# A graph network kernel: node table split among the first sorting steps, second table loaded in portions, attention one-hot with contiguous columns

## The chip, the core and the metric

The kernel runs on one core of one Trainium2 chip (trn2). The metric is the device time of one execution in microseconds, lower is better. Engines: PE is TensorE (its weight loads are listed apart as PEld), DVE VectorE, ACT ScalarE, POOL GpSimd, SP SyncE, which issues most of the transfers.

## What is computed

3125 nodes with 256 features, 53125 edges (`src`, `dst`), ordered by destination. Two residual blocks, cut to what matters:

```python
h = relu(layernorm(x))                       # block 1: two graph convolutions
h = graph_conv(h, gw1, gb1)                  # rows scaled by out_deg**-0.5, summed over the edges by dst,
h = relu(graph_conv(relu(h), gw2, gb2))      # scaled by in_deg**-0.5, times W, plus b
x = x + h
h = relu(layernorm(x))                       # block 2: attention
xn = layernorm(h) * gamma + beta
for W, a_src, a_dst, heads in two_layers:    # 4 heads of 64, and 8 heads of 32
    g = xn @ W
    e = leaky_relu((g*a_src)[src] + (g*a_dst)[dst])     # also one self loop per node
    a = softmax of e over the edges of each dst
    out = segment_sum(g[src] * a, dst) + b
x = x + h + elu(concat(out1, out2)) @ Wu + bu
```

## The kernel before

The kernel has four stages, each a block of instructions per engine, with a change of block between them at which all engines meet.

**First stage** (`phase_a`, L191 to L684). The edge lists are read, one-hots of them (`count`, 17 pieces, L486) are multiplied on TensorE for degrees and block sizes, and between the pieces the node table `x_all` (125 partitions x 25 blocks x 256) is normalized, passed through ReLU and multiplied by the first weight matrix. `ST0` pieces are counted ahead of the statistics of `x_all`. Then VectorE works out a plan (`plan`, L347): which 2304 edges make up each sorting step, which node block a step belongs to, and how many steps there are (`niter_i`). SP writes the plan to DRAM and reads it back into `step_i` and `plan_i` (L418 to L424). ScalarE and VectorE split each of the 25 blocks of `x_all`, scaled by `sout`, into three bf16 parts that sum to the fp32 value: `split` and `rest` on VectorE (L531, L536), two activations on ScalarE (L623). Two blocks are split ahead of the plan, six between its two halves (L561), 17 behind it (L583). The parts are the table `G[0]`, which the first convolution multiplies.

**First convolution** (`gcn1_*`, L908 to L1059, run by L1178 to L1220). One step per node block, 25 steps, software-pipelined: POOL's `prepare` works four steps ahead of the sums, VectorE's `sort_hot` and `sort_rank` three, `sort_place` two, `hots` one; TensorE sorts edges into slots by one-hot products (`ranks`, `places`), builds 25 adjacency tiles (`build`, L810), and multiplies each with the three parts of `G[0]` (`sums`, L829). The order of work on each engine is written out by hand, and semaphores alone tie the engines. A step's result is split into three parts again and stored to `parts_d` (L1059). The slots of each step are stored to `slots_d` for the second convolution. `run` (L795) unrolls the first steps, loops over four steps at a time, and adds a tail.

**Between the convolutions** SP waits for the last store, loads all of `parts_d` into `G[1]` with ten transfers (L1182), and loads the slots of the first two steps (L1191). The second convolution's block begins on VectorE with the one-hots of step 0 and then the products of the attention weights with the attention vectors, written to `wcat` (L1233 to L1246); TensorE waits for these ahead of its first sums (L1252).

**Second convolution** (`gcn2_*`): as the first, without sorting, with `G[1]`; then the layer norms and the projections for attention, stored to `table3` and `side_d`.

**Attention** (`phase_c`, L1262 on). 25 steps of 2304 edges, 18 tiles of 128 edges in two groups of nine. POOL gathers the source rows of each tile from `table3` by an indirect transfer (L1770) into a ring of five groups. VectorE writes a one-hot of the edges' destinations, `hotb` (`edge_hot`, L1353), two steps ahead; TensorE transposes its 18 tiles in three groups of six (`turn_hot`, L1546) through one PSUM bank, from which ScalarE copies them (`hot_out`) to `hotT`; ScalarE also casts `hotb` to fp32 (`hot_f32`, L1667). TensorE's order in a step is in `gat_tensor` (L1621): sums of weighted rows, `turn_last`, `turn_back`, denominators (which free a ring group), `to_nodes`, `to_edges`, `out_project`, with the three `turn_hot` near the end.

In the kernel before `hotb` lies with the tile number innermost, so that the 125 columns of one tile are nine elements apart:

```python
hotb = sc("hotb", [P, SLOTS, BP, HALF], BF16)
iota_h = sc("iota_h", [P, BP, HALF], BF16)
...
dve.tensor_tensor(hotb[:, q % SLOTS], iota_h[:],
                  dwb[:, g * HALF:(g + 1) * HALF].unsqueeze(1).to_broadcast([P, BP, HALF]),
                  ALU.is_equal).then_inc(s_hb, 1)
...
last = pe.transpose(pb4b[0:BP, (j % 6) * P:(j % 6 + 1) * P],
                    hotb[:, (2 * u + g) % SLOTS, :, j % HALF], iden_b[:])
```

Of the kernel before, what the change touches and what calls it, by code (L numbers as in the profile page):

```python
# [14 lines left out]
F32 = mybir.dt.float32  # L15
# [8 lines left out]
D = 256  # L24
BP = 125
# [69 lines left out]
def gnn(nc, x, src, dst, gw1, gb1, gw2, gb2, gamma, beta, aw1, as1, ad1, ab1, aw2, as2, ad2, ab2,  # L95
        wu, bu, out):
    ctx = ExitStack()
    with ctx:
# [79 lines left out]
        step_i = sg("step_i", [1, P * PG, 2], I32)  # L178

# [11 lines left out]
        with phase_a:  # L191
# [4 lines left out]
            ST0 = 4  # L196
# [9 lines left out]
            x_all = sa("x_all", [BP, NS, D])  # L206
# [8 lines left out]
            sout = sa("sout", [BP, NS])  # L215
# [26 lines left out]
            spare = G[1].rearrange("p b n -> p (b n)")[:, 0:8 * PIECE].bitcast(F32).rearrange(  # L242
                "p (i n) -> p i n", i=4)
            piece_i = spare[:, 0].bitcast(I32)
            piece_f, count_up, before = (spare[:, i] for i in range(1, 4))
# [25 lines left out]
            s_p0 = sem("s_p0a")  # L271
            s_r1 = sem("s_r1a")
            s_p1 = sem("s_p1a")
# [105 lines left out]
            with nc.Block() as block:  # L379
# [84 lines left out]
                def _(dve):  # L464
# [66 lines left out]
                    def split(b):  # L531
                        dve.wait_ge(s_p0, b + 1)
                        dve.scalar_tensor_tensor(x_all[:, b], x_all[:, b], sout[:, b:b + 1], G[0][:, b, 0:D],
                                                 ALU.mult, ALU.subtract).then_inc(s_r1, 1)

                    def rest(b):  # L536
                        dve.wait_ge(s_p1, b + 1)
                        return dve.tensor_tensor(G[0][:, b, 2 * D + 2:GW], x_all[:, b], G[0][:, b, D + 2:2 * D + 2],
                                                 ALU.subtract)

                    dve.wait_ge(s_sc, 1)
                    split(0)
                    split(1)
# [17 lines left out]
                    for b in range(2, 8):  # L561
                        split(b)
                        rest(b - 2)
# [18 lines left out]
                    dve.tensor_copy(niter_i[:, 0:3], num[:, 0:3]).then_inc(s_plan, 1)  # L582
# [3 lines left out]
                    rest(NS - 2)  # L586
                    rest(NS - 1)
# [4 lines left out]
                def _(act):  # L592
# [28 lines left out]
                    act.wait_ge(s_hw, NS)  # L621
                    act.wait_ge(s_sc, 1)
                    for b in range(NS + 1):  # L623
                        if b < NS:
                            act.activation(G[0][:, b, 0:D], x_all[:, b], ACT.Copy,
                                           scale=sout[:, b:b + 1]).then_inc(s_p0, 1)
                        if b > 0:
                            act.wait_ge(s_r1, b)
                            act.copy(G[0][:, b - 1, D + 2:2 * D + 2], x_all[:, b - 1]).then_inc(s_p1, 1)
# [59 lines left out]
        with phase_b:  # L689
# [76 lines left out]
            s_g2 = [sem(f"s_g2_{i}") for i in range(5)]  # L766
            t_oh = sem("t_oh")
# [27 lines left out]
            def run(eng, body, first, tail):  # L795

                n = eng.value_load(niter_i[0:1, 2:3], min_val=5, max_val=MAXIT)
                for j in range(first, USTEP + 1):
                    body(Step(0, j - 1), False)
                with eng.Fori(0, n) as it:  # L800
                    for u in range(USTEP):
                        body(Step(it, USTEP + u), False)
                for d in range(tail):
                    body(Step(n, USTEP + d), True)
                return Step(n, USTEP)
# [23 lines left out]
            def sums(pe, k, part, g, left, total):  # L829

                bank = pb[5 + k.slot(0, 2)]
                for s in part:
                    if s % 4 == 0:
                        pe.wait_ge(left, k.times(NG, 0, s // 4 + 1))
                    if g == 1 and k.fixed and k.at(0) == 0 and s % 5 == 0:
                        pe.wait_ge(s_g2[s // 5], 32)
# [1058 lines left out]
```

## Time and profile before

| | us |
|---|---|
| median of 3 runs | 1788.29 |
| lowest, highest | 1783.0, 1791.62 |
| the profiled execution | 1786.58 |
| its span in the profile | 1784.8 |

| engine | busy us | share of the span |
|---|---|---|
| PE | 1572.3 | 88% |
| PEld | 1175.8 | 66% |
| DVE | 1270.9 | 71% |
| ACT | 566.1 | 32% |
| POOL | 715.0 | 40% |

The shares are means over stages with different limits, so they are read by stage. The first stage lasts until about 118 us, the first convolution's sums run from 146 to 479 us, those of the second from 523 to 841 us, and attention from 864 us to the end. Times in the rows are microseconds from the start of the span; "L1597" is a line of the kernel; what stands in brackets, or after "idle", is how long the engine stood idle before an instruction and what ended that.

### The profile page before, as it was taken

The page shows a single profiled execution, that of the slowest core. Times are in us where ns is not written, and L with a number is a line of the kernel's source. Part 1 is how long each engine was busy: PE and PEld are TensorE (multiplying, and loading weights), DVE is VectorE, ACT ScalarE, POOL GpSimd, SP SyncE. Part 2 cuts the span into 40 slices and gives each one's busy share as a digit, 9 for nine tenths or more (in the row PEclk, how much of TensorE's full clock was granted, in tenths as well). Part 3 has the DMA queues.
Part 4 walks back from the last instruction along what each step waited for, and adds up shares of the span by engine and source line. Part 5 has one row for each costly group of instructions (what it writes and reads, how often), then busy time and mean ns, then how long its engine had stood idle before and what let it go on. Part 6 is the DMA issues. An engine that isn't in the chain of part 4 may idle for free.

```text
span 1784.8 us, 35646 instructions
## 1 busy us (share of the span) xinstructions
PE 1572.3 (88%) x12040; PEld 1175.8 (66%) x12040; DVE 1270.9 (71%) x2772; ACT 566.1 (32%) x1220; POOL 715.0 (40%) x777
## 2 busy tenths in 40 slices
PE   3809999999739999998249999999999999999997
PEld 3707888888628777776136676676666666667664
DVE  8767677677537777777157678787778778777764
ACT  1633333433313333333121233223223233232321
POOL 1025323323100000000385667767767666775820
PEclk9959999999959999999559799999989999998998
DMA  6000010000041111111464555655655655664631
GB/s 154 2 3 10 19 22 17 17 21 17 22 121 32 46 43 44 42 45 41 119 197 127 154 144 156 178 160 154 173 159 144 170 161 140 168 184 137 169 85 28
DMA packets 110270, 170.65 MB, mean 96 GB/s; under 512 B 54526, under 2 KB 73839, under 8 KB 110015
## 3 DMA queue, kind: packets, MB, share of 16 engines
q0 software_dynamic: 36000, 121.68, 24.1%
q1 hardware_dynamic: 74152, 47.44, 11.2%
q8 instruction: 69, 1.13, 0.3%
q14 instruction: 49, 0.40, 0.1%
HBM read 150.29 MB, written 19.21 MB: 95 GB/s over the span
## 4 chain that ended last, share of the span: by engine, by line
PE 45%; DVE 2%; issue 2%; POOL 1%; DMA 1%; ACT 0%; SPq 0%; DVEq 0%; ACTq 0%; POOLq 0%
PE bank L1597 24%; PE bank L1578 6%; PE bank L1604 5%; PE bank L1557 5%; PE bank L1618 2%; PE bank L1589 2%; POOL ring L1770 1%; PE bank L1611 1%; PE bank L1564 0%; DVE ring L1468 0%; DMA side_c<-side 0%; DMA ring<-table,idx 0%; PE bank L1570 0%; DVE rb L1436 0%; DVE mx L1430 0%
## 5 line engine op out<-in xcount | busy, mean ns | idle before, releaser
L1770 POOL DMA_INDIRECT ring<-table,idx x450 | 576.8, 1282 | 262.5 <-issue 136.0
L1597 PE MATMUL bank<-ring,hot 128*125 128x512 f32 x900 | 479.5, 656 | 2.6 <-issue 1.3
L1468 DVE TENSOR_TENSOR ring<-ring,ex 128x1536 f32<-128x1536 f32 (+2 forms) x75 | 249.8, 3357 | 20.4 <-ACT ex L1683 11.7
L1597 PEld LDWEIGHTS bank<-ring,hot 128*125 128x125 f32 x900 | 166.8, 205 | 126.7 <-issue 122.8
L838 PE MATMUL bank<-g_one,adj 125*128 125x257 bf16 x1875 | 246.3, 273 | 0.0
L838 PE MATMUL bank<-g_two,adj 125*128 125x257 bf16 x1875 | 240.3, 275 | 5.2 <-DVE wcat L1244 5.2
L826 ACT CAST adj<-bank 128x504 bf16<-128x504 f32 (+1 forms) x364 | 190.9, 534 | 93.2 <-PE bank L816 86.6
L838 PEld LDWEIGHTS bank<-g_two,adj 125*128 125x128 bf16 x1875 | 177.4, 98 | 27.8 <-issue 5.4
L838 PEld LDWEIGHTS bank<-g_one,adj 125*128 125x128 bf16 x1875 | 172.2, 98 | 19.2
L816 PE MATMUL bank<-oh_d,oh_q 128*128 128x126 bf16 x1300 | 133.5, 221 | 34.3 <-DVE oh_d L184 33.9
L1786 POOL MEMSET endc<- 128x18 f32 x1 | 0.1, 113 | 401.0 <-POOLq L1222 401.0
L1578 PEld LDWEIGHTS bank<-fl,hot 128*125 128x125 f32 x900 | 119.7, 204 | 39.5 <-issue 39.5
L1557 PEld LDWEIGHTS bank<-iden_b,hotb 128*125 128x125 bf16 x450 | 107.5, 314 | 56.8 <-issue 19.8
L1690 ACT ACTIVATE neg<-bank,nabT 128x125 f32<-128x125 f32 x100 | 28.2, 366 | 363.6 <-PE bank L1611 363.6
L1557 PE MATMUL bank<-iden_b,hotb 128*125 128x128 bf16 x450 | 110.9, 387 | 28.4 <-DVE hotb L1362 19.4
L816 PEld LDWEIGHTS bank<-oh_d,oh_q 128*128 128x128 bf16 x1300 | 102.5, 100 | 47.1 <-DVE oh_d L184 34.9
L184 DVE TENSOR_TENSOR oh_q<-iota_b,slots 128x3200 bf16<-128x3200 bf16 x52 | 94.7, 1821 | 35.3 <-DMA slots<-slots_d 26.5
L1664 ACT COPY hotT<-bank 125x768 bf16<-125x768 bf16 x75 | 59.9, 798 | 173.3 <-PE bank L1557 173.3
L1604 PEld LDWEIGHTS bank<-ex,hot 128*125 128x125 f32 x900 | 106.1, 191 | 13.0 <-issue 13.0
L1578 PE MATMUL bank<-fl,hot 128*125 128x17 f32 x900 | 113.0, 266 | 1.9 <-DVE fl L1408 1.9
L1671 ACT CAST hot<-hotb 128x1125 f32<-128x1125 bf16 x50 | 111.4, 2281 | 0.0
L1604 PE MATMUL bank<-ex,hot 128*125 128x16 f32 x900 | 104.4, 259 | 0.0
(286 smaller groups left out, 2014.2 us busy)
## 6 DMA issues: line engine op xcount, KB each, us to landing
self_h<-table SPq DMA_DIRECT2D x29, 257.8 KB
ring<-table,idx POOLq DMA_INDIRECT x450, 4.0
table<-row SPq DMA_DIRECT2D x25, 257.8 KB
parts_d<-stage SPq DMA_DIRECT2D x25, 188.0 KB
g_two<-parts_d SPq DMA_DIRECT2D x5, 842.2 KB
side_c<-side SPq DMA_DIRECT2D x29, 132.8 KB
xrow<-in_x_dram SPq DMA_DIRECT2D x27, 125.0 KB
side<-rowS SPq DMA_DIRECT2D x25, 132.8 KB
```

Source lines behind the costliest of these rows:

```text
L184: return dve.tensor_tensor(to.rearrange("p i (n t) -> p i n t", t=2), iota.unsqueeze(1).to_broadcast([p, count, width // 2, 2]), values.un ...
L816: last = pe.matmul(group_bank(k, g)[:, i * DW:(i + 1) * DW], oh_q[:, k.slot(1, 2), s], oh_d[:, k.slot(1, 2), s], start=True, stop=True)
L826: act.copy(adj[:, k.slot(1, 2), GROUPS[g][0]:GROUPS[g][0] + m, 0:DW], group_bank(k, g)[:, 0:m * DW].rearrange("p (i n) -> p i n", i=m)).th ...
L838: last = pe.matmul(bank[:, 0:w], adj[0:BP, k.slot(0, 2), s], G[g][:, s, lo:lo + w], start=(s == 0 and i == 0), stop=(s == NS - 1 and i == 2))
L1468: dve.tensor_tensor(v, v, w, ALU.mult).then_inc(s_ms, 1)
L1557: last = pe.transpose(pb4b[0:BP, (j % 6) * P:(j % 6 + 1) * P], hotb[:, (2 * u + g) % SLOTS, :, j % HALF], iden_b[:])
L1578: last = pe.matmul(pb[5][0:BP, 400:401 + HEADS], hot[:, (2 * u + j // HALF) % SLOTS, j % HALF], fl[:, j], start=(j == 0), stop=(j == TILES ...
L1597: pe.matmul(pb[NUMB[u]][0:BP, :], hot[:, q, j], ring[:, q, j * ROW3:j * ROW3 + 2 * D], start=a, stop=z)
L1604: last = pe.matmul(pb[3][0:BP, 0:HEADS], hot[:, (2 * u + g) % SLOTS, j], ex[:, u, g * HALF + j], start=(g == 0 and j == 0), stop=(g == 1 a ...
L1664: act.copy(hotT[:, 6 * m:6 * m + 6], pb4b[0:BP, 0:6 * P].rearrange("p (j n) -> p j n", j=6)).then_inc(s_oc, 1)
L1671: act.copy(hot[:, q % SLOTS], hotb[:, q % SLOTS].rearrange("p v j -> p j v")).then_inc(f.hot, 1)
L1770: pool.indirect_dma_start(ring[:, q % SLOTS, j * ROW3:(j + 1) * ROW3], None, table3, bass.IndirectOffsetOnAxis(idx[:, u, t:t + 1], 0)).the ...
```

## The change

1. `x_all` moves into the memory of `G[1]`, which is not in use yet, and the split of its 25 blocks moves from the first stage to the first convolution: 9, 8 and 8 blocks at the head of the pipeline's first three steps (numbered -3, -2, -1), on ScalarE and VectorE. TensorE's first sums wait for the blocks they need. `ST0` goes from 4 to 3.
2. POOL clears only the two last columns of `adj`.
3. `G[1]` is loaded in portions: 115 of its 125 partitions when the store of block 22 has landed, five more after block 23, the last five after block 24. For this SP's `run` leaves the loop one round earlier and unrolls it. The first two slot loads of the second convolution are issued ahead of them.
4. The products for `wcat` move to steps 1 to 4 of the first convolution.
5. `hotb` keeps 128 contiguous columns per tile; the compare that writes it reads its values in pairs; transposes and copies have 128 rows instead of 125, of which 125 are used; `iota_h` shrinks.

```diff
+        x_all = G[1].rearrange("p b n -> p (b n)")[:, 0:2 * NS * D].bitcast(F32).rearrange("p (b n) -> p b n", b=NS)
...
-            ST0 = 4
+            ST0 = 3
...
-                    for b in range(2, 8):
-                        split(b)
-                        rest(b - 2)
                     blk, r, _, base = plan(ch, dve, 1, iota_c[:], st, one, nch, cumA)
...
-                    for b in range(8, NS):
-                        split(b)
-                        rest(b - 2)
...
+                if late is not None:
+                    for u in range(USTEP):
+                        body(Step(n, USTEP + u), False)
+                        late(u - USTEP, Step(n, USTEP + u))
...
+                        if g == 1:
+                            pe.wait_ge(s_g2[s // 5], 64)
+                        else:
+                            pe.wait_ge(s_q3, s + 5)
...
+            SPLIT = {-3: range(0, 9), -2: range(9, 17), -1: range(17, NS)}
+            def split_scalar(act, part):
+                for b in part:
+                    act.activation(G[0][:, b, 0:D], x_all[:, b], ACT.Copy, scale=sout[:, b:b + 1]).then_inc(s_q0, 1)
+                    for c in range(max(b - 1, 0), NS if b == NS - 1 else b):
+                        act.wait_ge(s_q1, c + 1)
+                        act.copy(G[0][:, c, D + 2:2 * D + 2], x_all[:, c]).then_inc(s_q2, 1)
+            def split_vector(dve, part):
+                for b in part:
+                    dve.wait_ge(s_q0, b + 1)
+                    dve.scalar_tensor_tensor(x_all[:, b], x_all[:, b], sout[:, b:b + 1], G[0][:, b, 0:D],
+                                             ALU.mult, ALU.subtract).then_inc(s_q1, 1)
+                    for c in range(max(b - 1, 0), NS if b == NS - 1 else b):
+                        dve.wait_ge(s_q2, c + 1)
+                        dve.tensor_tensor(G[0][:, c, 2 * D + 2:GW], x_all[:, c], G[0][:, c, D + 2:2 * D + 2],
+                                          ALU.subtract).then_inc(s_q3, 1)
...
+                    def fetch(lo, hi):
+                        for i in range(5):
                             sp.dma_start(G[1][lo:hi, 5 * i:5 * i + 5],
...
+                    def late(d, k):
+                        if d == -3:
+                            for j in range(-2, 0):
+                                gcn2_sync(sp, Step(0, j - 1), False)
+                        if d >= -2:
+                            passed(sp, s_parts, k.times(16))
+                        if d == -2:
+                            fetch(0, 112)
+                            fetch(112, 115)
+                        elif d >= -1:
+                            fetch(120 + 5 * d, 125 + 5 * d)
...
-                    pool.memset(adj[:], 0.0).then_inc(s_bc, 1)
+                    pool.memset(adj[:, :, :, DW:P], 0.0).then_inc(s_bc, 1)
...
+                    def before(j):
+                        if j in SPLIT:
+                            split_vector(dve, SPLIT[j])
+                        if 1 <= j <= 4:
+                            if j == 1:
+                                dve.wait_ge(s_w, 16 * 15)
+                            alphas(dve, (j - 1) // 2, (j - 1) % 2)
...
-            hotb = sc("hotb", [P, SLOTS, BP, HALF], BF16)
-            iota_h = sc("iota_h", [P, BP, HALF], BF16)
-            dwb = sc("dwb", [P, TILES], BF16)
-            hotT = sc("hotT", [BP, TILES, P], BF16)
+            hotb = sc("hotb", [P, SLOTS, HALF, P], BF16)
+            iota_h = sc("iota_h", [P, P], BF16)
+            dwb = sc("dwb", [P, TILES, 2], BF16)
+            hotT = sc("hotT", [P, TILES, P], BF16)
...
-                    last = pe.transpose(pb4b[0:BP, (j % 6) * P:(j % 6 + 1) * P],
-                                        hotb[:, (2 * u + g) % SLOTS, :, j % HALF], iden_b[:])
+                    last = pe.transpose(pb4b[:, (j % 6) * P:(j % 6 + 1) * P],
+                                        hotb[:, (2 * u + g) % SLOTS, j % HALF], iden_b[:])
...
-                    act.copy(hot[:, q % SLOTS], hotb[:, q % SLOTS].rearrange("p v j -> p j v")).then_inc(f.hot, 1)
+                    act.copy(hot[:, q % SLOTS], hotb[:, q % SLOTS, :, 0:BP]).then_inc(f.hot, 1)
```

## Rows read from the trace of the kernel before

**Rows 1.** Two stretches: length, busy us by engine (instructions), granted clock, DMA share, GB/s.

```profile
480.00:520.00 40.00, 4.36 (x31) 3.42 (x31) 9.82 (x17) 4.49 (x11) 0.00 (x0) 0.55 0.58 145
1000.00:1200.00 200.00, 199.23 (x1161) 134.80 (x1162) 156.79 (x363) 61.14 (x101) 140.78 (x108) 0.94 0.60 163
```

**Rows 2.** Two groups of instructions: busy us, mean ns | idle before, by releaser.

```profile
L1770 POOL DMA_INDIRECT ring<-table,idx x450 | 576.8, 1282 | 262.5 <-issue 136.0 <-PE bank L1604 126.5
L1557 PEld LDWEIGHTS bank<-iden_b,hotb 128*125 128x125 bf16 x450 | 107.5, 314 | 56.8 <-issue 19.8 <-DVE hotb L1362 19.6 <-ACT hotT L1664 14.5
```

**Rows 3.** The chain of waits in attention: start us, us, what.

```profile
1061.65 1.73 PE bank L1618 x8
...
1296.71 1.73 PE bank L1618 x8
1299.30 1.17 PE bank L1557 x6
1301.37 1.52 PE bank L1557 x6
1304.82 1.38 PE bank L1557 x6
1333.41 1.73 PE bank L1618 x8
...
1739.70 1.73 PE bank L1618 x8
```

**Rows 4.** Timeline of an attention step: start us, us, what [idle before].

```profile
1294.25 1.51 PE L1589 MATMUL bank<-rb,hotT 125*128 125x32 bf16 x54
1305.28 4.96 DVE L1468 TENSOR_TENSOR ring<-ring,ex 128x4608 f32<-128x4608 f32 x1
1305.63 5.42 POOL L1770 DMA_INDIRECT ring<-table,idx  x1 [4.67 <-PE bank L1604]
1306.03 4.49 PE L1597 MATMUL bank<-ring,hot 128*125 128x512 f32 x6
1315.07 0.23 PE L1570 MATMUL bank<-ident,cin 16*128 16x16 f32 x1
```

**Rows 5.** Timeline between the convolutions.

```profile
465.07 0.34 SPq L1059 DMA_DIRECT2D parts_d<-stage  x1
...
486.12 0.33 SPq L1059 DMA_DIRECT2D parts_d<-stage  x1
489.58 4.24 SPq L1184 DMA_DIRECT2D g_two<-parts_d  x10
...
511.86 1.82 DVE L184 TENSOR_TENSOR oh_q<-iota_b,slots 128x3200 bf16<-128x3200 bf16 x1 [26.49 <-DMA slots<-slots_d]
515.47 2.81 PE L816 MATMUL bank<-oh_d,oh_q 128*128 128x126 bf16 x25 [31.95 <-DVE oh_d L184]
523.47 2.72 PE L838 MATMUL bank<-g_two,adj 125*128 125x257 bf16 x12 [5.19 <-DVE wcat L1244]
```

**Rows 6.** Timeline of the first stage's end and the first convolution's start.

```profile
103.69 0.47 DVE L533 SCALAR_TENSOR_TENSOR x_all<-x_all,sout,g_one 125x256 f32<-125x256 f32 x1
104.42 0.47 DVE L533 SCALAR_TENSOR_TENSOR x_all<-x_all,sout,g_one 125x256 f32<-125x256 f32 x1
108.48 0.25 SPq L424 DMA_DIRECT2D plan_i<-plan_n  x1
118.29 5.44 POOL L1198 MEMSET adj<- 128x6400 bf16 x1
128.24 0.40 DVE L184 TENSOR_TENSOR oh_s<-iota_b,par_e 128x468 bf16<-128x468 bf16 x1 [10.05 <-POOL par_e L872]
141.05 3.36 POOL L869 TENSOR_SCALAR load_d<-dst_w,cut 128x36 bf16<-128x36 int32 x1 [0.21 <-POOL par L868]
146.41 1.83 PE L838 MATMUL bank<-g_one,adj 125*128 125x257 bf16 x15
```

More of the change, by code:

```diff
@@ L241, in gnn @@
             PIECE = E // 25
[L242 to L245, printed above, removed]
+            spare = sa("spare", [BP, 2, PIECE])
+            piece_i = G[1].rearrange("p b n -> p (b n)")[:, 2 * NS * D:2 * (NS * D + PIECE)].bitcast(I32)
+            piece_f = oh_r.rearrange("p i j n -> p (i j n)")[:, 0:2 * PIECE].bitcast(F32)
+            count_up, before = spare[:, 0], spare[:, 1]
             larger = sa("larger", [BP, PIECE])
@@ L793, in passed, with run @@
                     eng.sem_inc(s_gate, 1)
-            def run(eng, body, first, tail):
-                n = eng.value_load(niter_i[0:1, 2:3], min_val=5, max_val=MAXIT)
+            def run(eng, body, first, tail, before=None, late=None):
+                part = 0 if late is None else 1
+                n = eng.value_load(niter_i[0:1, 2 + part:3 + part], min_val=5 - part, max_val=MAXIT)
                 for j in range(first, USTEP + 1):
+                    if before is not None:
+                        before(j)
                     body(Step(0, j - 1), False)
@@ L1179, in _ @@
                 def _(sp):
-                    last = run(sp, lambda k, end: gcn1_sync(sp, k, end), -5, 1)
-                    passed(sp, s_parts, last.times(16))
-                    for i in range(5):
-                        for lo, hi in ((0, WIDE), (WIDE, BP)):
+                    def fetch(lo, hi):
+                        for i in range(5):
                             sp.dma_start(G[1][lo:hi, 5 * i:5 * i + 5],
@@ L1186, in _ @@
                                          ).then_inc(s_g2[i], 16)
+                    def late(d, k):
[9 more added lines that the diff above has]
+                            fetch(120 + 5 * d, 125 + 5 * d)
+                    last = run(sp, lambda k, end: gcn1_sync(sp, k, end), -5, 1, late=late)
                     passed(sp, s_sst, last.times(16, 2))
@@ L1209, in _ @@
                     dve.wait_ge(s_bc, 6)
[L1210 removed]
+                    def before(j):
[5 more added lines that the diff above has]
+                            alphas(dve, (j - 1) // 2, (j - 1) % 2)
+                    run(dve, lambda k, end: gcn1_vector(dve, k, end), -3, 1, before)
                 @block.tensor
@@ L1219, in _ @@
                     act.wait_ge(s_bc, 6)
-                    run(act, lambda k, end: gcn1_scalar(act, k, end), -3, 1)
+                    run(act, lambda k, end: gcn1_scalar(act, k, end), -3, 1,
+                        lambda j: split_scalar(act, SPLIT[j]) if j in SPLIT else None)
             with nc.Block() as block:
```

91 lines of the change are left out of this document (33 added, 58 removed).

## The prediction

> **What bounds the kernel now.** I read the busy time by stage first [rows 1]. In the attention stage (the window from 1000 to 1200 us is a sample) TensorE is busy 199 of 200 us, at a mean granted clock of 0.94; between the two graph convolutions (480 to 520 us) it is busy 4.4 of 40 us. So time in attention comes only from TensorE's own work, and in the gap only from whatever TensorE waits for. Then the groups of instructions [rows 2]: the reader is to see the 450 transposes of the attention one-hot (L1557), whose weight load takes 314 ns each. Then the chain of waits [rows 3]: the output projection (L1618) starts at 1061.65 and, 20 steps later, at 1739.70, so a step is 33.9 us; single steps are up to 36.7 us (1296.71 to 1333.41). In one step the three groups of six transposes take 1.17, 1.52 and 1.38 us of the chain, 4.07 in all, up to 0.25 us apart. Last, the timeline of one attention step [rows 4], of the gap [rows 5] and of the start of the first convolution [rows 6], for who waits there for whom.
>
> **Attention: transposes, the largest term.** hotb now keeps its 9 one-hots as 128 contiguous columns instead of 125 columns nine elements apart, and this is the weight operand of the transposes. The nearest row for a bf16 weight of 128 contiguous columns with a short moving side is L816: 25 in 2.81 us [rows 5], in a stretch with a mean granted clock of 0.55 [rows 1], so 0.112 us apart there, and about 0.06 at full clock. I take 0.06 to 0.10 for a transpose: six in 0.36 to 0.60 us. Three such groups then take 1.1 to 1.8 us of a step instead of 4.07, which saves 2.3 to 3.0 us; I take 2.8. They lie on TensorE's path: from the end of to_edges (1294.25 + 1.51 = 1295.76) to the next sums (1306.03) TensorE works through 10.3 us, the three groups among them [rows 3, 4].
>
> What is late next? Two loops, both counted from that end of to_edges. (1) VectorE: its second weighing of rows ends 14.5 us later (1305.28 + 4.96), and after the carry (some 0.8 us, an estimate) TensorE can run turn_back at +15.3; today it gets there at +19.3 (1315.07). From there to the end of the next to_edges is 33.9 - 19.3 = 14.6 us of TensorE, so this loop closes at 29.9 us. (2) The gathers: 18 a step at 1.28 us and 0.30 us of issue between them (136 us of idle time by "issue" over 450) [rows 2] make 28.4 us. They start when the denominators (L1604) free a ring slot, and POOL waits 126.5 us in all for that, about 5.1 us a step [rows 2]. With 2 to 3 us until the last rows land (an estimate) this loop closes near 30.9 us. TensorE alone would need 33.9 - 2.8 = 31.1. The three limits almost meet; I take TensorE's, 2.8 us less a step. Of the 25 sets of 18 transposes, one lies under the first gathers and saves nothing, one lies in the open ahead of the loop (3 us), 23 are in the loop: 23 x 2.8 + 3 = **67 us**. Bounds: 40 us if the step stops at 32.3 (rival 1), 95 us if it reaches 29.9.
>
> The other attention edits stand beside this at nothing. The cast to fp32 on ScalarE (hot_f32) reads rows of 125 contiguous elements instead of a stride of nine; ScalarE is busy 61 of 200 us [rows 1], and the cast can only end earlier. The compare on VectorE grows from 1125 to 1152 elements, in pairs as the compare at 511.86 has them (1.82 us for 3200, [rows 5]), so about 0.66 to 0.8 us each, about what it needs today (estimate). iota_h on POOL shrinks by 9 times ahead of the first gather, which waits for loads.
>
> **The gap between the convolutions.** Before, SP stores the last block at 486.12, waits until 489.58 (3.46 us until it has landed), and issues all ten loads of G[1] in 4.24 us; the slot load of the second convolution is queued behind them, and VectorE's first one-hot waits for it until 511.86 [rows 5]. So the ten loads are done after 22.3 us at most. TensorE builds at 515.47 and then waits 5.19 us for the attention weights (wcat), until 523.47. The change starts 115 of 125 partitions once the store of block 22 (465.07) has landed, at 468.5, beside the last two steps; 115/125 of 22.3 us ends at 489.0. The store of block 23 is issued meanwhile and queued behind that load, as the slot load was; so SP passes it at 489.0, issues five loads (2.1 us), stores block 24 at 491.1 instead of 486.1, passes it at 494.6, issues the last five by 496.7. The slot loads of steps 0 and 1 were issued before all this. Block change about 1 us (estimate): one-hots from 498 to 501.6 (515.47 - 511.86), 2.81 us of building, sums at 504.4: 19.1 us earlier. No idle time between building and sums, where today there are 5.19 us with the clock at half: 2 us more. **21 us** gained; bounds 14 (the load runs slower beside the last steps) and 27 (the stores aren't held up). What queues behind SP's new waits: window loads of steps that don't exist, and the two stores, counted above.
>
> **The alpha products.** Four rounds on VectorE, at most 2.0 us each (all four between 515.47 and 523.47 [rows 5]), move to the head of steps 1 to 4 of the first convolution, ahead of sort_hot. That convolution is bound by TensorE; the order on VectorE is fixed, so what follows in a step (one-hots for the next build) comes up to 2 us late. Between 0 and 8 us; I take a quarter, **2 us lost**, since the one-hots for a build are made ahead of it.
>
> **The split of the node table.** One block costs 0.73 us on VectorE (103.69 to 104.42 [rows 6]); 25 blocks 18 us. In the first stage 6 of them lie between planning steps (4.4 us) and 17 behind the plan. They go; but SP still writes the plan out and reads it back (last issue at 108.48, landed about 110.7, an estimate), so the stage now ends by SP: 110.7 - 4.4, and 1.5 less for ST0 = 3 (the statistics start one count earlier, whose widest compare is as wide as the 1.82 us one of [rows 5]; one count more follows), plus a new planning step of 0.2 and 1 for the change of blocks: about 106.1 instead of 117.8, 11.7 us earlier.
>
> In the first convolution VectorE stands idle for 10.05 us until 128.24, behind POOL's memset of 5.44 us and the first prepare [rows 6]. The memset shrinks to 2 of 128 columns, which gives perhaps 1.3 us, as the window load then lands last. Nine blocks (6.6 us) fit into the idle time. The other 16 don't: each half stands in VectorE's order between one sort_rank and the next sort_hot, so 11.7 us come on the path, and some 2 us for a colder TensorE and a held-up POOL. Sums begin 28.6 us after the start of the block today (146.41 - 117.8; VectorE, after two short memsets, is idle from 118.2), then 28.6 - 1.3 + 11.7 + 2 = 41.0: at 147.1 instead of 146.4. So the split moves from one open place to another; I take **1 us lost**, bounds 4 gained and 5 lost.
>
> POOL is what could make this worse. A prepare instruction that meets a one-hot takes 3.36 us (141.05 [rows 6]), and a gather that meets the weighing 5.42 instead of 1.28 [rows 2, 4]. The Trainium skill, page "SBUF — State Buffer", section "Who interferes with whom", has the rule for it: a VectorE instruction with two SBUF inputs holds off a GpSimd instruction that reads SBUF. By it each of the ten prepare instructions could wait for one split instruction (up to 0.47 us [rows 6]), and the first sort would come 4.7 us later, 3 us worse than my sum; nothing else hangs on this sentence.
>
> **Sum.** Against the profiled execution (1786.58 us; its span is 1784.8): -67 - 21 + 2 + 1 = -85, so **1701.6 us**. The three runs of before have their median 1.7 us above that execution, within their own spread.
>
> **Rivals.** (1) The gathers bind sooner. Today the last rows of a step land barely ahead of their use, and POOL's 5.1 us of waiting per step includes their landing; if the loop closes at 32.3 us, attention gives 1.6 x 23 + 3 = 40 and the time is 1786.6 - 40 - 18 = 1729. For it: gathers blocked by weighing (5.42 us). Against: TensorE's denominators come earlier too, so slots are freed earlier. Chance 0.18. (2) The change doesn't do what it says: the transposes stay at 0.255 us because something other than the layout sets their weight load. Then only the gap is left: 1786.6 - 18 = 1769. Against it: the weights of L816 have contiguous columns and pass at 0.112 us even at the lower clock, those of L1557 take 314 ns each [rows 2, 5]. Chance 0.05. (3) The step goes to VectorE's limit of 29.9 us: -95 - 18, so 1674. Chance 0.13. (4) Slower: with TensorE no longer the only limit it waits inside each step and its clock falls to the lower level (1.2 GHz) for long stretches, in every step as in today's 36.7 us steps: 23 x (36.7 - 33.9) - 18 = +46, so 1833. It decides from a mean step of 34.7 us. For it: the mean clock is 0.94 today, not 1 [rows 1]; against: only single steps are that long today [rows 3]. Chance 0.03.
>
> **How the numbers follow.** Forecast 0.61 (steps of 30.4 to 31.9 us, so 1686 to 1720, and 5 us to either side for the gap and the start); rivals 0.18, 0.05, 0.13, 0.03. A range that leaves out 2 in 10 takes in rival 1 and most of rival 3: 1674 to 1738. A measurement here can tell some 0.5% (9 us) from no change: faster than that in all cases but (4) and the far end of (2): 0.95; same 0.02; slower 0.03.
>
> **What would show it.** In the profile of the changed kernel: L1557 with a weight load near 100 ns and six transposes in 0.4 to 0.6 us; steps of 30.4 to 31.9 us between L1618s; POOL's wait for L1604 down from 5.1 to some 2 us a step; first sums of G[0] near 147 us, and the gap from G[0]'s last sums to G[1]'s first 21 us shorter. It is wrong if the step stays above 32.5, if the transposes keep their pace, or if the first sums come after 152.

## The result, and the profile after

The changed kernel takes 1730.95 us (median; 1727.05 to 1734.02), the kernel before 1789.95 us in the same comparison: ratio 0.9654, 95% interval 0.9619 to 0.969. The forecast was 1701.6 us within 1674 to 1738. The profiled execution took 1733.38 us, its span is 1731.6 us: 53 us less than before, where the sum said 85. The missing 32 us are found by laying the stages side by side (us, from the two timelines; "loop" runs from the first to_edges of the attention stage to the last, 24 steps):

| stage | before | after | measured | forecast |
|---|---|---|---|---|
| start to first sums of G[0] | 146.4 | 152.3 | +5.9 | +0.7 |
| sums of G[0], first to last | 332.7 | 333.4 | +0.7 | +2 |
| pause to the first sums of G[1] | 44.4 | 31.7 | -12.7 | -21, with the next row |
| sums of G[1], first to last | 318.0 | 314.1 | -3.9 | |
| last sums of G[1] to the loop | 77.2 | 77.1 | -0.1 | -3 |
| loop of the attention stage | 818.6 | 775.4 | -43.2 | -64 |
| loop to the end | 47.6 | 47.5 | 0 | 0 |

First the loop, by stretches (length, busy us of PE, PEld, DVE, ACT, POOL with instructions, granted clock, DMA share, GB/s). Before, the whole loop and one step at full clock:

```profile
918.70:1737.20 818.50, 805.89 (x4660) 544.38 (x4660) 631.34 (x1450) 244.47 (x397) 543.88 (x416) 0.93 0.56 154
1027.30:1059.20 31.90, 31.82 (x198) 21.91 (x197) 26.23 (x60) 9.71 (x16) 18.62 (x14) 1.00 0.48 130
```

After, the whole loop, a step at full clock and a step that waits:

```profile
908.70:1684.10 775.40, 734.20 (x4661) 468.74 (x4662) 629.53 (x1451) 192.28 (x398) 537.86 (x416) 0.93 0.59 162
1099.20:1129.00 29.80, 28.99 (x196) 18.83 (x196) 26.51 (x61) 8.43 (x19) 22.14 (x18) 1.00 0.64 173
1001.50:1035.20 33.70, 30.85 (x198) 19.55 (x199) 26.78 (x62) 8.25 (x19) 27.30 (x22) 0.95 0.67 182
```

TensorE's busy time fell by 805.9 - 734.2 = 71.7 us, more than the 64 that the forecast took out of the loop. But its idle time rose from 12.6 to 41.2 us, at the same mean clock: 28.6 us of the gain turned into waiting. The groups of instructions after (busy us, mean ns | idle before, by releaser):

```profile
L1796 POOL DMA_INDIRECT ring<-table,idx x450 | 571.1, 1269 | 230.9 <-issue 140.9 <-PE bank L1630 89.7 <-DMA side_c<-side 0.3
L1583 PEld LDWEIGHTS bank<-iden_b,hotb 128*128 128x128 bf16 x450 | 30.6, 104 | 61.0 <-issue 27.3 <-DVE hotb L1385 19.1 <-ACT hotT L1690 14.5
L1697 ACT CAST hot<-hotb 128x1125 f32<-128x1125 bf16 x50 | 54.1, 1133 | 0.0
L1412 DVE COPY ash<-ring 128x144 f32<-128x144 f32 x50 | 12.6, 283 | 44.3 <-DMA ring<-table,idx 44.3
```

The transposes' weight load went from 314 [rows 2] to 104 ns. POOL's wait for a slot fell only from 126.5 [rows 2] to 89.7 us, and VectorE's copy `ash`, which needs the last gathered rows of a step, waits 44.3 us for gathers, 25.3 of them ahead of the loop and 19.0 in it. The kernel before had that row too, with 24.6 us ahead of the loop and 15.6 in it, and the forecast did not use it:

```profile
L1386 DVE COPY ash<-ring 128x144 f32<-128x144 f32 x50 | 12.4, 280 | 40.3 <-DMA ring<-table,idx 40.3
```

The waiting step in the timeline (start us, us, what [idle before]):

```profile
1001.54 1.51 PE L1615 MATMUL bank<-rb,hotT 125*128 125x32 bf16 x54 [0.20 <-DVE rb L1463]
1006.04 2.21 POOL L1796 DMA_INDIRECT ring<-table,idx  x1 [0.30 <-issue]
...
1014.39 0.28 DVE L1412 COPY ash<-ring 128x144 f32<-128x144 f32 x1 [3.16 <-DMA ring<-table,idx]
1015.79 4.96 DVE L1494 TENSOR_TENSOR ring<-ring,ex 128x4608 f32<-128x4608 f32 x1
1015.82 0.77 PE L1590 MATMUL bank<-ident,cpk 128*16 128x128 f32 x3 [2.53 <-DVE cpk L1418]
1016.85 4.73 POOL L1796 DMA_INDIRECT ring<-table,idx  x1 [0.31 <-issue]
...
1035.15 1.51 PE L1615 MATMUL bank<-rb,hotT 125*128 125x32 bf16 x54 [0.22 <-DVE rb L1463]
```

VectorE waits 3.16 us for rows, TensorE behind it 2.53 us (`cpk` and `cin` are the carry between tiles, which TensorE turns for VectorE). POOL doesn't wait at all here, but one gather beside the second weighing takes 4.73 us instead of 0.95. Six of the 24 steps wait so; steps at full clock without a wait take 29.8 us. One of those:

```profile
1099.23 1.51 PE L1615 MATMUL bank<-rb,hotT 125*128 125x32 bf16 x54
...
1110.27 4.96 DVE L1494 TENSOR_TENSOR ring<-ring,ex 128x4608 f32<-128x4608 f32 x1
...
1116.01 0.20 PE L1596 MATMUL bank<-ident,cin 16*128 16x16 f32 x1 [0.48 <-DVE cin L1424]
...
1129.05 1.51 PE L1615 MATMUL bank<-rb,hotT 125*128 125x32 bf16 x54 [0.35 <-DVE rb L1463]
```

Here TensorE waits for VectorE alone, behind the second weighing and at the end of the step. Of TensorE's 41.2 us of idle time in the loop, 18.9 lie in the six steps that wait for rows, 10.8 in fifteen others (0.7 each), 6.6 in the first step, as before, and 4.9 in two steps, for most of which the profile names no cause (3.0 in the same two before).

The start, after:

```profile
77.99 0.60 DVE L511 TENSOR_REDUCE cnt<-down 125x1 f32<-125x425 f32 x1
...
100.64 0.16 DVE L564 CAST niter_i<-num 1x4 int32<-1x4 f32 x1
...
105.53 0.25 SPq L421 DMA_DIRECT2D plan_i<-plan_n  x1
109.42 0.20 POOL L1223 MEMSET tri<- 128x128 bf16 x1 [100.04 <-POOLq L376]
...
114.76 0.82 POOL L880 CAST src_v<-src_w 128x18 f32<-128x18 int32 x1 [4.24 <-DMA cut<-steps_d]
...
120.73 0.40 DVE L186 TENSOR_TENSOR oh_s<-iota_b,par_e 128x468 bf16<-128x468 bf16 x1 [2.29 <-POOL par_e L889]
...
144.43 0.40 DVE L186 TENSOR_TENSOR oh_s<-iota_b,par_e 128x468 bf16<-128x468 bf16 x1
...
152.34 0.83 PE L823 MATMUL bank<-g_one,adj 125*128 125x257 bf16 x6
```

The last planning step ends at 100.80 instead of 103.78 us, VectorE is then idle until the block changes at 109.42, the one-hots of three sorting steps (`oh_s`) are written from 120.73 to 144.43, and the sums begin at 152.34. The pause between the convolutions, after:

```profile
471.78 0.33 SPq L1076 DMA_DIRECT2D parts_d<-stage  x1
475.21 4.38 SPq L1199 DMA_DIRECT2D g_two<-parts_d  x10
...
489.79 0.88 SPq L1076 DMA_DIRECT2D parts_d<-stage  x1
499.96 1.64 SPq L1199 DMA_DIRECT2D g_two<-parts_d  x5
502.86 0.32 SPq L1076 DMA_DIRECT2D parts_d<-stage  x1
508.14 1.61 SPq L1199 DMA_DIRECT2D g_two<-parts_d  x5
511.27 1.83 DVE L186 TENSOR_TENSOR oh_q<-iota_b,slots 128x3200 bf16<-128x3200 bf16 x1 [19.22 <-PEq L1194]
...
517.49 1.53 PE L823 MATMUL bank<-g_two,adj 125*128 125x257 bf16 x12
```

### The profile page after: what moved, and what is told of

Same layout as the page of the kernel before. It is cut to its first block, busy times and chain, and to the rows that moved or that the text cites. A ratio compares the mean times of both kernels' runs of the same rounds, so it can differ in the third digit from the quotient of the medians.

```text
span 1731.6 us, 35656 instructions
## 1 busy us (share of the span) xinstructions
PE 1495.6 (86%) x12040; PEld 1096.2 (63%) x12040; DVE 1269.2 (73%) x2773; ACT 512.0 (30%) x1220; POOL 707.3 (41%) x777
## 4 chain that ended last, share of the span: by engine, by line
PE 23%; issue 9%; POOL 7%; DVE 7%; DMA 3%; ACT 1%; SPq 0%; DVEq 0%; POOLq 0%; ACTq 0%
PE bank L1623 12%; POOL ring L1796 7%; PE bank L1604 5%; PE bank L1630 3%; DMA ring<-table,idx 2%; DVE ring L1494 2%; PE bank L1615 1%; PE bank L1644 1%; DVE pre L1415 1%; PE bank L1637 1%; PE bank L1583 0%; DVE ash L1412 0%; DMA side_c<-side 0%; DVE car L1423 0%; DVE et L1474 0%
## 5 line engine op out<-in xcount | busy, mean ns | idle before, releaser
L1796 POOL DMA_INDIRECT ring<-table,idx x450 | 571.1, 1269 | 230.9 <-issue 140.9
L1623 PE MATMUL bank<-ring,hot 128*125 128x512 f32 x900 | 474.6, 650 | 4.7 <-issue 4.7
L1494 DVE TENSOR_TENSOR ring<-ring,ex 128x1536 f32<-128x1536 f32 (+2 forms) x75 | 249.6, 3356 | 19.5 <-ACT ex L1709 11.7
L1623 PEld LDWEIGHTS bank<-ring,hot 128*125 128x125 f32 x900 | 163.1, 201 | 122.0 <-issue 119.4
L798 PE MATMUL bank<-oh_d,oh_q 128*128 128x126 bf16 x1300 | 133.0, 220 | 26.4 <-DVE oh_d L186 25.6
L186 DVE TENSOR_TENSOR oh_q<-iota_b,slots 128x3200 bf16<-128x3200 bf16 x52 | 94.7, 1821 | 27.3 <-PEq L1194 19.2
L880 POOL CAST src_v<-src_w 128x18 f32<-128x18 int32 x29 | 33.2, 1144 | 192.1 <-DMA cut<-steps_d 192.1
L186 DVE TENSOR_TENSOR oh_d<-iota_b,slots 128x3150 bf16<-128x3150 bf16 x52 | 94.5, 1818 | 0.0
L1690 ACT COPY hotT<-bank 128x768 bf16<-128x768 bf16 x75 | 59.9, 799 | 99.8 <-PE bank L1583 99.8
L1583 PEld LDWEIGHTS bank<-iden_b,hotb 128*128 128x128 bf16 x450 | 30.6, 104 | 61.0 <-issue 27.3
```

Of the source, the lines that this page charges most:

```text
L186: return dve.tensor_tensor(to.rearrange("p i (n t) -> p i n t", t=2), iota.unsqueeze(1).to_broadcast([p, count, width // 2, 2]), values.un ...
L798: last = pe.matmul(group_bank(k, g)[:, i * DW:(i + 1) * DW], oh_q[:, k.slot(1, 2), s], oh_d[:, k.slot(1, 2), s], start=True, stop=True)
L880: ch.step(pool.tensor_copy(src_v[:], src_w[:, i]))
L1494: dve.tensor_tensor(v, v, w, ALU.mult).then_inc(s_ms, 1)
L1583: last = pe.transpose(pb4b[:, (j % 6) * P:(j % 6 + 1) * P], hotb[:, (2 * u + g) % SLOTS, j % HALF], iden_b[:])
L1623: pe.matmul(pb[NUMB[u]][0:BP, :], hot[:, q, j], ring[:, q, j * ROW3:j * ROW3 + 2 * D], start=a, stop=z)
```

## The experiments

Theory: the gathers, slow because they meet the weighing, became the limit in the steps that wait, and VectorE's loop in the others. Rivals: TensorE and its clock alone set the step, or another part of the change took the gain back.

### The two halves of the change

e1 is the kernel before with the edits to hotb, iota_h, dwb and hotT alone; e2 has all the others.

> The kernel before with the attention part of the change alone. The changed kernel's trace puts the attention loop (first to_edges to last, 24 steps) at 775.4 us against 818.5 before. Theory A (the attention part by itself gives what is seen there, and the loop is held at a mean step of 32.3 us by the gathers and the clock): 43 us faster than before, about 1746 us, transposes' weight load 104 ns. Theory B (the forecast's 67 us is there, and something in the other parts takes 20 of it back, such as the earlier start of the attention stage): 64 to 67 us faster, about 1722 us, mean step 31.3.

> The kernel before with everything but the attention part: split moved, second table loaded in portions, alpha products moved. If the parts are independent: first sums of G[0] near 152.3 (5.9 later than before), the pause between the convolutions 31.7 us (12.7 shorter), the second convolution's sums 314 us (3.9 shorter), so 10 us faster, about 1779 us; attention steps as before, mean 34.1. The forecast had 18 us here, 1771. If the attention part had made one of these stages longer, this run would show 18.

Measured: e1 1744.87 us (ratio 0.9763, 0.9692 to 0.9833), e2 1779.51 us (0.9939, 0.9912 to 0.9966), before 1792.53. So 47.7 and 13.0 us, 60.7 together; the whole change gave 59. The interval of e1 alone is some 13 us to either side, and at 2% e1 is unclear and e2 the same; within that the halves add up. The stages of the profiled executions say it more sharply: e1's loop lasts 776.5 us, as in the changed kernel (775.4), and e2's first sums come at 150.32 and its pause is 30.00 us. So the missing time lies in each half, not between them. In e1's loop TensorE is busy 724.0 us, so idle for 52.5 us, and nine steps wait for rows instead of six.

### Gathers and weighing apart

```diff
-w = ex[:, u, g * HALF + a:g * HALF + z]...
+w = exw[:, g * HALF + a:g * HALF + z]...        # exw: PSUM bank 3
+act.activation(exw[:], et[:], ACT.Exp).then_inc(s_ex, 1)
-pe.matmul(pb[3][0:BP, 0:HEADS], hot..., ex...)
+pe.matmul(dens[:, g * HEADS:(g + 1) * HEADS], hot..., ex...)   # in bank 6
```

> The changed kernel, with a second copy of the edge weights ex written to PSUM by ScalarE; VectorE's weighing of the gathered rows takes its second input from there, so that it reads one SBUF tensor instead of two. The denominators move to another bank in two halves. TensorE's work is the same. Theory A (gathers set the step, and they are slow because they meet the weighing): gathers at 0.95 us also beside the weighing, POOL waiting for slots 7 us a step or more, VectorE's 3 us waits for rows gone, steps of 29.5 to 30.5, about 1675 to 1690 us. Theory A2 (gathers set the step, but any weighing delays them, whatever it reads): gathers still up to 4.7 us, about 1731. Theory B (TensorE and its clock set the step): gathers faster, the time unchanged, about 1731. The Trainium skill, page SBUF — State Buffer, section Who interferes with whom, says that a VectorE instruction with at most one SBUF input does not contend with GpSimd; by it theory A's gathers follow.

Measured: 1698.55 us (median; 1696.67 to 1723.16), 32 less than the changed kernel; ratio to before 0.9482 (0.9429 to 0.9535). Its groups, and the stretch of its loop:

```profile
L1803 POOL DMA_INDIRECT ring<-table,idx x450 | 445.7, 991 | 324.0 <-PE bank L1634 185.1 <-issue 137.1 <-DMA side_c<-side 1.8
L1415 DVE COPY ash<-ring 128x144 f32<-128x144 f32 x50 | 12.0, 279 | 25.1 <-DMA ring<-table,idx 25.1
```

```profile
906.80:1649.90 743.10, 715.78 (x4660) 459.89 (x4660) 630.15 (x1450) 200.10 (x421) 412.49 (x416) 0.96 0.61 169
```

A gather takes 0.99 us on the mean and none over 1.5, also beside a weighing that is as long as before (3351 ns on the mean, 3356 in the changed kernel). In the changed kernel 44 of 450 take over 1.6 us (up to 5.1), and each of the 44 overlaps a weighing in time. POOL now waits for slots, 185 us; VectorE's wait for rows falls to what lies ahead of the loop.

The loop is 32.3 us shorter, but only 13.9 of them are waiting: TensorE's idle time falls from 41.2 to 27.3 us. The other 18.4 us are TensorE's own work done faster (busy 734.2 to 715.8 us), at a granted clock of 0.96 against 0.93. No run shows that the edit raised the clock: e11 below has the same edit, and its loop was granted 0.93 and lasted 762.6 us, 13 less than the changed kernel's. e3's own four executions go from 1696.67 us at a mean clock of 0.934 to 1723.16 at 0.917. Against e1, whose loop had nearly e3's clock (0.95), the idle time is 25.2 us less. So the collision of gathers and weighing costs some 14 to 25 us here (an estimate from these idle times, 41.2 and 52.5 against 27.3), not 32.

The second way to relieve POOL leaves gathers out, the ninth of each half, so that a ninth of the edges is missing from the sums:

```diff
-for j in range(HALF):
+for j in range(HALF - 1):
```

> The changed kernel without the last of every nine gathers: 16 a step instead of 18; the rows of that tile are zeros, so a ninth of the edges is missing from the sums. VectorE's and TensorE's work is unchanged. Theory A (the gathers set the step): POOL saves 2 x 1.25 us at least a step, its loop falls below TensorE's 29.1 us at full clock, and the steps go to 29.5 to 30.0: 24 x 2.3 = 55 us faster than the changed kernel, about 1676 us. Theory B (TensorE and its clock): within 5 us of 1731.

Measured: 1718.17 us, 13 less than the changed kernel, not 55. Its groups and its loop:

```profile
L1796 POOL DMA_INDIRECT ring<-table,idx x400 | 491.6, 1229 | 304.1 <-PE bank L1630 177.5 <-issue 125.7 <-DMA side_c<-side 0.9
```

```profile
902.20:1677.50 775.30, 749.40 (x4661) 480.63 (x4662) 628.31 (x1450) 192.05 (x398) 459.26 (x367) 0.91 0.53 145
```

The waits for rows are gone here as well and TensorE is idle for only 25.9 us. But the loop of the profiled execution is as long as the changed kernel's, since TensorE's own work took 15 us longer: the granted clock was 0.91, and in eight steps of 34.3 to 34.5 us it was 0.85 on the mean. Over its four executions the clock was 0.915 to 0.922, against 0.920 to 0.929 for the changed kernel; where both were granted 0.922, one execution each, they took 1709.2 and 1734.0 us. By this one pair freeing POOL gave some 25 us at an equal clock, and the clock took half of it. Why it fell more often in this kernel and less in e3 isn't settled.

The same PSUM edit in the kernel before tells whether the gathers cost time there:

> The kernel before with the edit of e3_weights_in_psum alone (weighing reads ex from PSUM, denominators in another bank). In the loop of the kernel before TensorE is idle 12.7 of 818.6 us, though VectorE waits 3 us for rows in steps that begin with a late gather. Theory A (before, TensorE alone set the step, and the gathers' delay was covered; it became the bound only when the transposes shrank): gathers at 0.99 us, loop within 10 us of 818, time within 10 us of before. Theory B (the delay cost time before as well): as much faster as the same edit made the changed kernel, 30 us.

```profile
L1777 POOL DMA_INDIRECT ring<-table,idx x450 | 437.6, 972 | 402.7 <-PE bank L1608 269.4 <-issue 133.0 <-DMA side_c<-side 0.3
```

```profile
922.80:1743.90 821.10, 805.67 (x4660) 544.62 (x4660) 629.58 (x1450) 252.84 (x421) 404.14 (x415) 0.93 0.55 153
```

1791.76 us against 1795.14, ratio 0.9971 (0.9935 to 1.0006): nothing that can be measured, though the gathers were as fast as in e3. Before, TensorE's own work covered the waits: VectorE waited some 3 us for rows in five steps of the loop, and TensorE stood idle in these for 0.3 us at most. One and the same collision cost nothing there and 14 to 25 us here.

### More work for TensorE

```diff
-last = pe.transpose(...)
+for _ in range(2):
+    last = pe.transpose(...)
```

> The changed kernel with each of the 18 transposes of an attention step made twice (the second overwrites the first with the same values): 18 x 0.083 = 1.5 us more of TensorE's work a step, 36 us over 24 steps, at full clock; nothing else is added. Theory T (TensorE's own work sets the step, as the forecast has it): 33 to 40 us slower than the changed kernel, about 1767 us, TensorE's idle time in the loop still 41 us. Theory L (loops through VectorE at 29.8 us and through the gathers stand beside TensorE's 29.1): part of the added work fills the idle time, at least 0.7 us a step and the 2.3 us of a step that waits for rows: 12 to 22 us slower, about 1750, idle time down to 20 to 25 us.

```profile
909.40:1703.30 793.90, 752.31 (x5093) 492.64 (x5094) 626.85 (x1451) 192.83 (x400) 542.38 (x416) 0.94 0.57 158
```

Measured: 1751.88 us, 21 more, and a loop of 793.9 us, 18.5 more. The added work was smaller than priced: at full clock TensorE is busy 30.0 us a step instead of 29.0, so 1.0 us and not 1.5, and theory T would then say 24 us. The sum alone hardly tells the two apart; the steps do. A step at full clock without a wait went from 29.8 to 30.0 us only, so TensorE had not set it, and now it does (busy 30.0 of 30.0). But TensorE's idle time did not shrink as theory L said (41.6 us): nine steps wait for rows instead of six, up to 4.6 us, and the copy ash waits 60.8 us in all. Two of the three groups of transposes stand ahead of the denominators that free the slots, so doubling them may delay the gathers too; that reason was only read from the order of the code.

### Which property of the layout

e10 takes 125 of the 128 contiguous columns as weights: `hotb[:, slot, j % HALF, 0:BP]`.

> The changed kernel with the transposes taking 125 of the 128 contiguous columns of a one-hot as weights. If the stride of nine elements made the old weight load 314 ns, contiguous columns alone are enough: weight load at 100 to 110 ns, time as the changed kernel's within 5 us. If the full 128 columns are needed, it stays above 200 ns and the steps are 1 to 2 us longer.

```profile
L1583 PEld LDWEIGHTS bank<-iden_b,hotb 128*125 128x125 bf16 x450 | 35.5, 145 | 60.0 <-issue 26.1 <-DVE hotb L1385 19.3 <-ACT hotT L1690 14.5
```

1727.27 us, in one execution: no difference to the changed kernel's 1727.05 to 1734.02. The stride accounts for 314 to 145 ns, the last three columns for 145 to 104. The Trainium skill, page "TensorE: Matmul & The Clock Gate", section "Weight-path perf modes — Fast Weight Load (FWL) and DoubleRow", says that a fast load is used when there are 128 weights that are not fp32; the step from 145 to 104 ns agrees with it in direction.

### The start and the pause

e5 splits blocks 0 to 11 behind the plan and the rest ahead of the first sort.

```diff
-SPLIT = {-3: range(0, 9), -2: range(9, 17), -1: range(17, NS)}
+SPLIT = {-3: range(12, NS)}
+split_vector(dve, range(12))     # behind niter_i, in the first stage
```

> The changed kernel with the split of the node table in other places: blocks 0 to 11 in the first stage behind the plan, while SP writes the plan out and reads it back (VectorE is idle there from 100.8 to 109.5 us), the other 13 ahead of the first sort_hot, none between the sorting steps. Theory A (the 16 blocks that stood between the sorting steps lay on the path, 16 x 0.73 = 11.7 us): first sums of G[0] at 140 to 142 instead of 150 to 152, so 10 us faster than the changed kernel, about 1721 us. Theory B (POOL's prepare, slowed by VectorE's split instructions, sets the first sort, 13 blocks ahead of it make that worse, and the first stage ends later): first sums at 146 or later, under 5 us gained.

```profile
121.44 0.39 DVE L211 TENSOR_TENSOR oh_s<-iota_b,par_e 128x468 bf16<-128x468 bf16 x1
...
140.38 1.83 PE L848 MATMUL bank<-g_one,adj 125*128 125x257 bf16 x15
```

Theory A: the first sort starts 0.7 us later than in the changed kernel, the first sums come 12.0 us earlier, and the time is 1717.10 us, 14 less. Other kernels with the changed kernel's split have their first sums at 149.9 to 152.1 us, so 9.5 to 12 us is the safer reading.

e6 waits for the last block's store, and issues the last five loads, at the head of the second convolution's program instead of the end of the first's.

> The changed kernel with the wait for the last block's store, and the last five loads of G[1], moved from the end of the first convolution's program to the head of the second's, so that the other engines don't wait for them at the change of blocks. Theory A (the one-hots and the building of the second convolution, 6.2 us from 511.27 to 517.49, stand behind SP's last loads): they run while the last loads do, sums begin 2 to 3 us after the last issue, the pause is 4 to 6 us shorter (25 instead of 30), 1726 us. Theory B (the pause is set by the loads themselves, the first 115 partitions included, landing late): pause and time as before.

```profile
502.14 1.82 DVE L186 TENSOR_TENSOR oh_q<-iota_b,slots 128x3200 bf16<-128x3200 bf16 x1 [12.16 <-PEq L1200]
...
505.37 1.61 SPq L1196 DMA_DIRECT2D g_two<-parts_d  x5
...
508.55 1.95 PE L823 MATMUL bank<-g_two,adj 125*128 125x257 bf16 x12
```

Theory A: the one-hots start 3.2 us ahead of the last loads' issue, and the pause is 24.8 us instead of 31.7 (28.9 to 31.1 in the other kernels with that code, so 4 to 7 us). In the whole time (1729.12 us) this is lost in the spread, as its loop came out 3 us longer.

e7 starts the first portion one step earlier: 110 partitions behind block 21's store, five more behind each later one.

> The changed kernel with the first portion of G[1] (now 110 partitions) started one step earlier, behind the store of block 21 instead of 22, and five partitions more behind each later store. Theory A (what the forecast missed in the pause, 8 us, is the time that the stores of the last two blocks spend queued behind this portion's load): with the load over before them each store passes in 3.4 us, the pause shrinks to 22 to 24 us, 1724 us. Theory B (the stores take as long alone, or the load delays the last steps' own loads and stores by what it gains): the pause stays at 29 to 32, or the first convolution ends as much later.

```profile
469.46 9.87 SPq L1066 DMA_DIRECT2D goes<-steps_d  x1
...
491.13 1.64 SPq L1199 DMA_DIRECT2D g_two<-parts_d  x5
...
505.48 0.32 SPq L1076 DMA_DIRECT2D parts_d<-stage  x1
510.59 1.61 SPq L1199 DMA_DIRECT2D g_two<-parts_d  x5
```

Theory A falls: the pause is 35.9 us, the time 1731.35. The big load now stands ahead of the last steps' small ones; SP itself is held for 9.87 us in issuing one of them, and the last block's store still takes 5.1 us, with only five partitions' loads ahead of it. So an earlier start doesn't take the delay away, it moves it; what holds the last store for 5.1 us stays open.

### A faster version

e3, e5 and e6 together:

> The changed kernel with the edits of e3_weights_in_psum, e5_split_in_plan_wait and e6_last_portion_later together. They act in three stages that follow one another, so their gains should add: 1731 - 32 - 12 - 5 = 1682 us. If the attention loop is held by something else again once the gathers are off its path, it can't be seen here; if one gain is given back in a later stage, the time is above 1690.

```profile
889.00:1651.60 762.60, 736.97 (x4661) 471.39 (x4662) 628.08 (x1451) 199.93 (x422) 412.74 (x416) 0.93 0.59 165
```

1689.38 us (1678.47 to 1700.89), ratio to before 0.9396 (0.9347 to 0.9445): faster than both kernels by 42 and 106 us, though not the 1682 us that were expected. Ahead of the loop the gains add: it begins at 889.0, 17.8 us earlier than e3's (906.8). In the profiled execution, the slowest of its four, the clock (0.93 against e3's 0.96) takes them back: TensorE's idle time in the loop is the same, 25.6 and 27.3 us, busy time 21 us more.

## Why the prediction was right or wrong

The time lies 29 us above the forecast and inside its range, because the range took in rival 1.

**The transposes: right.** Weight load 104 ns ("near 100"), TensorE's work at full clock down from 31.8 to 29.0 us a step (2.8, as forecast), by 71.7 us in the whole loop. The cast fell from 2281 to 1133 ns, the compare from 812 to 755 ns, at no cost, as forecast. The 3 us in the open ahead of the loop did not come (-0.1 us).

**What is late next: this step failed.** "The three limits almost meet; I take TensorE's, 2.8 us less a step" gave 31.1 us. Measured is a mean of 32.3, above all three limits, though TensorE's own work came to 30.6 us a step (734.2 over 24 steps). The limits bind in different steps. A step at full clock without a wait takes 29.8 us, and it is VectorE's loop, as the forecast had it: from the end of to_edges to `cin` 15.3 us, from there to the end of the next to_edges 14.5 (forecast 15.3 and 14.6). TensorE alone needs 29.0 there (e8 shows that it does not set that step, e3 that the gathers don't). In six steps the gathers bind: POOL is busy or issuing all the time (27.3 us of gathers, 22 of them with 0.30 us of issue each, in 33.7 us), while it stands idle for 2.8 us or more in all others but the last. The forecast's single loop for the gathers, 30.9 us from a mean gather of 1.28 us, doesn't have these steps in it. POOL's wait for a slot came to 3.6 us a step (89.7 over 25), not to some 2. Why it is these six steps isn't shown.

Rival 1, the gathers binding at 32.3 us, names what happened, and its time, 1729, is near the one that came; that is in part luck: the mean of 32.3 is made of two limits and the clock, and 1729 also holds 18 us for pause and start where 10 came. The forecast looked at POOL's 126.5 us of waiting [rows 2] and overlooked that VectorE already waited 40.3 us for rows, 15.6 of them in five steps of the loop, hidden behind TensorE. e9 shows that they cost nothing then. e3 shows that without them TensorE waits 13.9 us less now.

**Why gathers are slow.** The forecast knew the gather of 5.42 us beside the weighing [rows 4] and used it only as a point for rival 1. The Trainium skill, page "SBUF — State Buffer", section "Who interferes with whom", says that a VectorE instruction with two SBUF inputs holds off a GpSimd instruction that reads SBUF, and that one with at most one such input, outside the 2-port modes, doesn't. The traces agree: in the changed kernel the 71 gathers that overlap a weighing take 2.7 us on the mean, the other 379 take 1.0; in e3, with one input moved to PSUM, none takes over 1.5 us.

**The split: direction of the cost right, size wrong by 5 us.** First sums at 152.3 instead of 147.1 (150 to 152 in the other kernels with this split): 5.9 us lost, outside the forecast's own bound of 5, and past the 152 that it named as a sign of being wrong. The block began at 109.42 instead of 106.1. Of the 5.7 us that the plan was to come earlier, 3.0 came: the lower ST0 saved nothing (the count ends 0.8 us later, at 77.99 against 77.19) and the two blocks split ahead of the plan had covered a wait for TensorE, now open with 1.33 us. From the last read's issue to the block took 3.9 us (105.53 to 109.42), where the forecast had put 3.2. The smaller memset gave nothing either, since the window loads land last: the first oh_s came 11.3 us after the block began, 10.5 before. The 16 blocks between the sorting steps cost 13.4 us, not 11.7 (three oh_s 23.7 us apart instead of 10.3). POOL's first prepare took longer beside the split, as the gathers do beside the weighing: 6.0 us (114.76 to 120.73), against 4.2 before, its first five instructions 0.5 to 0.8 us each, against 0.2 to 0.3. The 3 us that the forecast had worked out for this and kept outside its sum would have brought it nearer (150.1). e5 shows that the 16 blocks did lie on the path.

**The pause: right in kind, 4 us too hopeful.** 16.6 us gained of 21, within the bounds of 14 and 27. The stores queued behind the load, as forecast, but longer: SP passed block 23's store 24.8 us after the first load was issued (forecast 20.5), and block 24's took 5.3 us, not 3.46. The second convolution's sums gave 3.9 us back instead of 2. After that the other engines waited at the change of blocks for SP's last loads; e6, which moves this wait into the next block, shows 4 to 7 us for it.

**The alpha products: right,** 0.7 us where 2 was taken.

**The clock.** Rival 4, slower by long stretches at the lower level, did not come: mean clock of the loop 0.93 before and after. But two steps of 37.7 us at 0.86 did; both also wait for rows, and steps at 0.85 without the wait take 34.3 us. The kernel before had one of 37.8 us too (at 0.82), where the prediction knew of 36.7.

## What to carry to other kernels

When the engine that is busy all the time gets less to do, look at every wait that stood beside it in the trace of before, above all the small ones of other engines for the same buffer: they are candidates for the next limit. Their sum there is no bound on what the gain can lose: VectorE waited 15.6 us for rows in the loop before, 19.0 in the changed kernel and 28.4 in e1. A mean duration (1.28 us) that mixes free instructions (0.95) and held-off ones (4.7) is not a rate to put into a loop; take the two apart by what runs beside them. And where limits almost meet and each varies from step to step, the mean step can lie above the largest of their means: the forecast took the largest, 31.1 us, and 32.3 came.

## What the runs showed of the hardware that was not expected

- Moving one input of VectorE's weighing from SBUF to PSUM leaves its duration alone (3356 and 3351 ns) and takes the gathers' mean from 1269 to 991 ns.
- A 128-column bf16 weight load takes 104 ns, a 125-column one 145 ns, both contiguous; with a stride of nine elements it was 314 ns.
- Behind a large load on a queue not only stores landed later (block 23's passed 10.2 us after its issue, where 3.46 was seen without the load), but the issuing engine was held too: in e7 one small load of SP took 9.87 us to issue, seen once.
- The granted clock differs between kernels whose TensorE work is the same (loop means 0.91, 0.93 and 0.96 in e4, the changed kernel and e3), and the difference is as large as an edit's: in the four executions of e11 it went from 0.923 to 0.938 and the time from 1700.9 to 1678.5 us.
